# Query section spread out, key and value fills shifted by half a head, feed-forward rows read back earlier, in a fused transformer layer on eight cores

**Profiler page.** The page is one execution under the profiler, slowest core; times in us unless marked ns, Lnnn a source line. Parts: engine busy times, 40 slices in busy tenths (PEclk is TensorE's granted clock), DMA queues, the critical chain, the costliest instruction groups (busy, mean ns, idle before and its releaser), DMA issues.

```text
span 2247.8 us, 41983 instructions; the slowest of 8 cores (2233.2 to 2247.8 us)
## 1 busy us (share of the span) xinstructions
PE 2153.4 (96%) x13596; PEld 1127.4 (50%) x13596; DVE 1405.7 (63%) x2001; ACT 1321.2 (59%) x1603; POOL 121.7 (5%) x230
## 2 busy tenths in 40 slices
PE   3999889999999999999999999999998899999998
PEld 2554434677777775444444444444443344444443
DVE  6872523788888886777777777777765543322221
ACT  3772311777888776777777777777623355322220
POOL 0000110000000000000000000000001000000000
PEclk9999999999999999999999999999999999999999
DMA  9976896788878856998998998988739977955551
GB/s 270 281 199 133 191 197 178 265 289 294 308 282 290 299 208 238 323 310 295 309 310 292 312 309 296 314 303 298 232 89 254 292 261 259 323 202 202 205 203 51
DMA packets 88142, 571.11 MB, mean 254 GB/s; under 512 B 10050, under 2 KB 10050, under 8 KB 25474
## 3 DMA queue, kind: packets, MB, share of 16 engines
q1 hardware_dynamic: 56482, 384.13, 50.0%
q0 software_dynamic: 31456, 184.30, 27.4%
HBM read 547.42 MB, written 48.23 MB: 265 GB/s over the span
## 4 chain that ended last, share of the span: by engine, by line
PE 87%; DMA 6%; DVE 4%; issue 2%; ACT 1%; DVEq 0%; POOL 0%; ACTq 0%; SPq 0%; POOLq 0%
PE pp L1223 34%; PE pp L1347 14%; PE pp L1093 6%; PE pp L1337 5%; PE pp L1178 4%; PE pp L1065 4%; PE pp L1128 4%; PE pp L1124 4%; PE pp L1153 3%; PE pp L1285 3%; DMA aos<-aob 2%; PE pp L1151 2%; DMA xr<-xk 1%; DVE accTw L656 1%; PE pp L1356 1%
## 5 line engine op out<-in xcount | busy, mean ns | idle before, releaser
L497 ACT ACTIVATE ptile<-pp 128x512 bf16<-128x512 f32 (+3 forms) x576 | 305.6, 561 | 120.4 <-PE pp L1157 72.3
L1223 PE MATMUL pp<-xqfm,tw 128*128 128x512 f16 x1024 | 241.9, 379 | 0.1
L1223 PE MATMUL pp<-tsum,ws 128*128 128x512 f16 x1024 | 241.9, 379 | 0.0
L1223 PE MATMUL pp<-xqfm,ws 128*128 128x512 f16 x1024 | 231.6, 379 | 0.0
L554 ACT ACTIVATE td2i<-dst,thr 128x2048 int16<-128x2048 f32 x48 | 96.1, 2002 | 209.7 <-PE pp L1347 165.8
L1178 PE MATMUL pp<-vg,ptile 128*128 128x129 bf16 x2112 | 213.4, 220 | 0.2 <-ACT ptile L497 0.2
L656 DVE TENSOR_REDUCE accTw<-svr 128x1 f32<-128x1024 f32 x160 | 193.4, 1209 | 0.0
L1178 PEld LDWEIGHTS pp<-vg,ptile 128*128 128x128 bf16 x2112 | 152.6, 98 | 61.9 <-issue 4.5
L924 DVE TENSOR_SCALAR td<-td2i 128x2048 bf16<-128x2048 int16 x48 | 33.2, 693 | 216.2 <-ACT td2i L554 216.2
L1347 PE MATMUL pp<-hqa,td 128*128 128x512 bf16 x748 | 163.4, 379 | 1.7 <-DVE hst L997 1.7
L537 ACT ACTIVATE twi<-gst,thr 128x2048 int16<-128x2048 f32 x62 | 124.1, 2002 | 69.3 <-PE pp L1223 69.3
(11 more groups left out here) (189 smaller groups left out, 3429.7 us busy)
## 6 DMA issues: line engine op xcount, KB each, us to landing
gst<-wgt SPq DMA_DIRECT2D x64, 1024.0 KB, 7.6
ust<-wut SPq DMA_DIRECT2D x64, 1024.0 KB, 9.0
dst<-wdt SPq DMA_DIRECT2D x64, 1024.0 KB, 5.8
sgb<-wdt POOLq DMA_DIRECT2D x58, 1024.0 KB, 7.3
svr<-wgt SPq DMA_DIRECT2D x52, 1024.0 KB, 7.1
ssr<-wut POOLq DMA_DIRECT2D x36, 1024.0 KB, 7.2
xr<-xk SPq DMA_DIRECT2D x32, 1024.0 KB, 7.5
hs<-hst POOLq DMA_DIRECT2D x30, 1024.0 KB, 7.5
```

Source lines behind the costliest of these rows:

```text
L497: e.activation(out=ptile[:, n % 4, q0:512], in_=banks[3 + n % 3][:, q0:512], func=AF.Exp, scale=SCALE, bias=EXPB).then_inc(ex_s, 1)
L1223: mm = e.matmul(out=banks[bank_no], lhsT=weights[:, fc, :], rhs=tokens[:, :, fc, :], start=(start and fc == 0), stop=(fc == 7), skip_group ...
```

**Starting point.**

- time, median of 3 runs: 2251.76 us (2251.28 to 2251.76)
- the profiled execution's own time: 2249.34 us
- its span, slowest core (7): 2247.8 us
- spans of the eight cores: 2233.2 to 2247.8 us
- granted TensorE clock, mean of each core: 0.992 to 0.996
- TensorE (PE) matmul busy: 2153.4 us, 96%
- VectorE (DVE), ScalarE (ACT), GpSimd (POOL) busy: 1405.7, 1321.2, 121.7 us
- DMA: 571.11 MB, mean 254 GB/s
- chain that ended last: PE 87%, DMA 6%, DVE 4%, issue 2%, ACT 1%

**Computes.**

```python
xn = layernorm(x)                                   # x: 2 x 4096 x 2048, float32
q = xn @ w_dq.T @ w_uq.T                            # through 1536, 16 heads of 128
k, v = split(xn @ w_dkv.T @ w_ukv.T)                # through 512
attn = softmax(causal(q @ k.T / sqrt(128))) @ v @ w_out.T
# weight_quant: s = max(mean(|w|), 1e-5); clip(round(w / s), -1, 1) * s
# act_quant:    t = 127 / max(max|x| of the token, 1e-5); clip(round(x * t), -128, 127) / t
bitlinear = lambda a, w: act_quant(a) @ weight_quant(w).T
ffn = bitlinear(silu(bitlinear(xn, w_gate)) * bitlinear(xn, w_up), w_down)   # hidden size 8192
return x + attn + ffn
```

**Patch.**

- The 32 tiles: the bias of a tile is computed in the round of its own statistics for the first 7 tiles instead of 3, and the copies of the transposed tiles out of PSUM come 1 round behind for tiles 0 to 7, then 2 and 3 (before: 3 throughout). The loads of the four compression weight blocks begin after the fourth tile has landed (before: one after each of the first four). No weight sums are taken in this section (before: four blocks on ScalarE).
- The query section: five places for the weight blocks (before four), the first five of which are requested during the tiles. The own tokens are worked on at blocks 1, 2, 4, 5, 7, 8, 10 and 11, their loads and stores go through SyncE's queue, and twelve blocks of weight sums go through three places (before: eight through four). One quarter of the key and value weights is loaded here and the other three during attention; before, all four quarters were loaded here.
- Attention: 8 items are built ahead of head 0. Head h builds its own second half and the first half of head h + 1, so the last head builds its own second half. In it two small products for the weight scales stand as items among the rest, and the first ternary weights are made there.
- The gate and up rows 0 and 1 are loaded before attention ends. The read-back of hidden rows has eight places instead of four, and the first four pairs are requested when the last gate and up rows have been converted. The output projection's results have four places instead of two.

The diff, cut to its core:

```diff
@@ -44,27 +44,34 @@
...
 def items_of(h):
-    fl = [f for j in range(8) for f in (("k", h + 1, j), ("v", h + 1, j))] if h + 1 < HN else []
-    return fl[:3] + [("o", h - 1, 0)] + fl[3:] if h >= 1 else fl
-
-
-FIRST_ITEMS = [f for j in range(8) for f in (("k", 0, j), ("v", 0, j))]
+    fl = [f for j in range(4, 8) for f in (("k", h, j), ("v", h, j))]
+    if h >= 1:
+        fl = fl[:3] + [("o", h - 1, 0)] + fl[3:]
+    if h == HN - 1:
+        return fl[:5] + [("s", h, 0)] + fl[5:6] + [("s", h, 1)] + fl[6:]
+    return fl + [f for j in range(4) for f in (("k", h + 1, j), ("v", h + 1, j))]
+
+
+FIRST_ITEMS = [f for j in range(4) for f in (("k", 0, j), ("v", 0, j))]
...
-NF, NU, NV, NS = 4, 8, 80, 42
-NG = 3 * FH - NF - NU - NV - NS
-V_FIRST, S_FIRST, G_FIRST = NF + NU, NF + NU + NV, NF + NU + NV + NS
+NU, NV, NS = 12, 80, 42
+NG = 3 * FH - NU - NV - NS
+V_FIRST, S_FIRST, G_FIRST = NU, NU + NV, NU + NV + NS
 V_RING, S_RING = 4, 2
 V_AFTER = (1, 2, 4, 5, 7, 8, 10, 11, 13, 14, 15)
...
+LAG = 7
+EVAC_AT = [j + (1 if j < 8 else 2 if j < 12 else 3) for j in range(NKC)]
+OWN_AT = [1 + 3 * it // 2 for it in range(8)]
 
...
-H_SLOT = [(p + 2) % 4 if p < 22 else p % 2 for p in range(FH // 2 - 2)]
+H_SLOT = [4 + p if p < 4 else (p + 2) % 4 if p < 22 else p % 2 for p in range(FH // 2 - 2)]
...
-        e.wait_ge(xn_s, NKC)
-        for it in range(NQT):
-            if it >= 2:
+
+        def load_own(it):
+            if it < 2:
+                e.wait_ge(xn_s, NKC - 5 + it)
+            else:
                 e.wait_ge(xqn_s, it - 1)
             e.dma_start(out=xo[:, it % 2, :], in_=xk_d[it * 128:(it + 1) * 128, :]).then_inc(xo_ld[it % 2], 16)
+
+        def store_own(it):
+            e.wait_ge(xt_v, 2 * (it + 1))
+            e.dma_start(out=xqs_d[it], in_=xqf[:, it % 2, :, :].rearrange("p f c -> p (f c)")
+                        ).then_inc(xqs_o[it % 2], 16)
+
+        def load_sum(u):
+            if u == 0:
+                e.wait_ge(xn_s, NKC)
+            elif u == 1:
+                e.wait_ge(dkv_mm, NKC)
+            elif u >= 3:
+                e.wait_ge(p_u, u - 2)
+            e.dma_start(out=usum[u % 3][:], in_=scale_blocks[u]).then_inc(p_in[u % 3], 16)
+
+        load_own(0)
+        load_own(1)
+        for u in range(3):
+            load_sum(u)
+        load_own(2)
+        load_own(3)
+        for it in range(4, NQT):
+            load_own(it)
+            store_own(it - 4)
+        for it in range(4, NQT):
+            load_sum(it - 1)
+            store_own(it)
+        for u in range(7, NU):
+            load_sum(u)
...
+            if b == NV - 6:
+                e.wait_ge(kv_ev, ITEM_NO["v", 11, 7])
+                load_gate(0)
+                load_up(0)
...
-            if p == 0:
+            if p in (0, 1):
+                e.wait_ge(hs_o[p], 16)
+                e.wait_ge(gt_s, FH - 3 + p)
+            elif p in (2, 3):
+                e.wait_ge(hs_o[p - 2], 32)
+                e.wait_ge(ut_s, FH - 5 + p)
+            elif p == 4:
                 e.wait_ge(hs_o[0], 16 * 15)
                 e.wait_ge(hs_o[1], 16 * 15)
                 e.wait_ge(h_v, FH)
-            elif p == 1:
+            elif p == 5:
                 e.wait_ge(hx_t, 1)
                 e.wait_ge(hm_v, FH)
-            elif p in (2, 3):
-                e.wait_ge(hq_v, 2 * (p - 1))
+            elif p in (6, 7):
+                e.wait_ge(hq_v, 2 * (p - 5))
             else:
...
-            e.wait_ge(x_in[cc], 16)
+            if cc == 0:
+                e.wait_ge(x_in[3], 16)
             e.dma_start(out=wdkv[:, cc, :, :].rearrange("p f c -> p (f c)"), in_=wdkv_d[cc]).then_inc(wk_in[cc], 16)
...
-        for j in range(NF):
-            e.wait_ge(xn_s, 5 * j + 5)
-            if j >= 2:
-                e.wait_ge(p_f, j - 1)
-            e.dma_start(out=(sfa, sfb)[j % 2][:], in_=scale_blocks[j]).then_inc(f_in[j % 2], 16)
-        e.wait_ge(p_f, NF)
-        for n in range(4):
-            e.dma_start(out=wring[:, n, :], in_=wdq_d[n]).then_inc(wr_in[n], 16)
-        for n in range(4, QCD + FD):
-            e.wait_ge(qp_mm, 2 * (n - 3))
+        def load_query_weight(n):
+            if n < 5:
+                e.wait_ge(xn_s, 20 + 2 * n)
+            else:
+                e.wait_ge(qp_mm, 2 * (n - 4))
             if n < QCD:
-                e.dma_start(out=wring[:, n % 4, :], in_=wdq_d[n]).then_inc(wr_in[n % 4], 16)
+                e.dma_start(out=wring[n % 5][:], in_=wdq_d[n]).then_inc(wr_in[n % 5], 16)
             else:
-                e.dma_start(out=wring[:, n % 4, 0:1536], in_=wuq_d[n - QCD]).then_inc(wr_in[n % 4], 16)
-            if 9 <= n < 9 + NQT:
-                it = n - 9
-                e.wait_ge(xt_v, 2 * (it + 1))
-                e.dma_start(out=xqs_d[it], in_=xqf[:, it % 2, :, :].rearrange("p f c -> p (f c)")
-                            ).then_inc(xqs_o[it % 2], 16)
-            if n in (5, 8, 14, 17):
-                cc = (5, 8, 14, 17).index(n)
-                if cc == 2:
-                    e.wait_ge(xqn_s, NQT)
-                e.dma_start(out=wukv[:, cc, :], in_=wukv_d[cc * 128:(cc + 1) * 128, :]).then_inc(wu_c, 16)
+                e.dma_start(out=wring[n % 5][:, 0:1536], in_=wuq_d[n - QCD]).then_inc(wr_in[n % 5], 16)
+
+        def load_kv_weight(p):
+            e.dma_start(out=wukv[:, p, :, :, :].rearrange("p u g c -> p (u g c)"), in_=wukv_d[p]).then_inc(wu_c[p], 16)
+
+        for n in range(QCD + FD):
+            load_query_weight(n)
+            if n == 10:
+                e.wait_ge(xn_s, NKC)
+                load_kv_weight(0)
...
+            if b in (4, 14, 24):
+                load_kv_weight(1 + b // 10)
...
-            if i < 3 or 4 <= i <= NKC:
-                j = i if i < 3 else i - 1
+            if i != LAG and i <= NKC:
...
-            if i >= 3:
-                j = i - 3
+            if i in EVAC_AT:
+                j = EVAC_AT.index(i)
...
-            if 2 <= n < NQT + 2:
-                own_scale(n - 2)
+            if n in OWN_AT:
+                own_scale(OWN_AT.index(n))
             q_evac(n, 0)
-            if 2 <= n < NQT + 2:
-                own_round(n - 2)
+            if n in OWN_AT:
+                own_round(OWN_AT.index(n))
             q_evac(n, 1)
-            if 4 <= n < NQT + 4:
-                own_evac(n - 4)
+            if n - 2 in OWN_AT:
+                own_evac(OWN_AT.index(n - 2))
         for n in range(QCD, QCD + FD):
             q_evac(n, 0)
             q_evac(n, 1)
+            if n - 2 in OWN_AT:
+                own_evac(OWN_AT.index(n - 2))
...
+                if f == ("v", HN - 1, 4):
+                    weight_scales()
+                elif f == ("s", HN - 1, 1):
+                    weight_thresholds()
+                    tern_first(0, 0)
+                elif f == ("v", HN - 1, 6):
+                    tern_first(0, 1)
+                elif f == ("k", HN - 1, 7):
+                    scale_diagonal()
...
-            if oc >= 2:
-                e.wait_ge(ao_o[oc % 2], 16 * (oc // 2))
-            e.tensor_copy(out=aob[:, oc % 2, :], in_=pp[(oc + 1) % 2][:]).then_inc(ao_v, 1)
+            if oc >= 4:
+                e.wait_ge(ao_o[oc % 4], 16 * (oc // 4))
+            e.tensor_copy(out=aob[oc % 4][:], in_=pp[(oc + 1) % 2][:]).then_inc(ao_v, 1)
...
-        e.wait_ge(dkv_s, NKC)
...
+                else:
+                    e.wait_ge(dkv_s, NKC - 3 + i)
...
-                if h == HN - 1:
-                    scale_step(t)
+                if h == HN - 1 and t == 27:
+                    scale_rows()
```

More of the change, by code:

```diff
@@ L132, in build_nc @@
     wdkv = at("wdkv", [128, KVCD, FD, 128], BF16, 164)
-    wring = at("wring", [128, 4, D], BF16, 180)
+    wring = tuple(at("wring%d" % i, [128, D], BF16, kb) for i, kb in enumerate((180, 184, 188, 192, 40)))
     xo = at("xo", [128, 2, D], F32, 60)
-    sfa, sfb = at("sfa", [128, D], F32, 180), at("sfb", [128, D], F32, 188)
     xnq = at("xnq", [128, D], F32, 92)
@@ L139, in build_nc @@
     xqf = at("xqf", [128, 2, FD, 128], F16, 196)
-    sring = at("sring", [128, 4, D], F32, 108)
+    usum = tuple(at("usum%d" % i, [128, D], F32, kb) for i, kb in enumerate((52, 164, 172)))
     svr = at("svr", [128, V_RING, D], F32, 108)
@@ L164, in build_nc @@
     hst = at("hst", [128, 4, NQ], F32, 140)
-    hpair = tuple(at("hpair%d" % i, [128, 2, NQ], F32, kb) for i, kb in enumerate((140, 148, 108, 116)))
+    hpair = tuple(at("hpair%d" % i, [128, 2, NQ], F32, kb) for i, kb in enumerate((140, 148, 108, 116, 40, 48, 56, 64)))
     drow = at("drow", [128, NQ], F32, 0.5)
@@ L170, in build_nc @@
     dgd = at("dgd", [128, 8, 128], F32, 128)
-    aob = at("aob", [128, 2, NQ], BF16, 132)
+    aob = tuple(at("aob%d" % i, [128, NQ], BF16, kb) for i, kb in enumerate((132, 134, 128, 130)))
     td1 = at("td1", [128, 2, 4, 4, 128], BF16, 158)
@@ L193, in build_nc @@
     x_in = tuple(sem("x_in%d" % i) for i in range(XR))
```

(137 more changed lines are left out.)

35 lines of the change are left out of this document (13 added, 22 removed).

**After the run.** Run time went down by 1.4%.

| | before | after |
|---|---|---|
| time, median | 2251.76 us (2251.28 to 2252.16) | 2218.61 us (2218.52 to 2221.15) |
| ratio to before | | 0.9856, 95% interval 0.9839 to 0.9873 |
| profiled execution: time, span of the slowest core | 2249.34, 2247.8 us | 2218.62, 2217.1 us |
| spans of the eight cores | 2233.2 to 2247.8 us | 2210.7 to 2217.1 us |
| PE matmul busy | 2153.4 us | 2135.6 us (187 matmul records are missing) |

The kernel is 33.2 us faster, 1.4%. In the runs further down some executions of the kernel before were disturbed, which makes several intervals wide; the lengths of sections are from the traces. The ratios under Experiments are to the kernel before run again beside each change.

A forecast was written before the change was run, and what follows sets the result against it. TensorE was taken to set the span, busy for all but 94.4 of 2247.8 us. Gains of 12 + 3 + 15 + 5 + 4 = 39 us, less 2 for small new waits, gave 2215 us, range 2198 to 2235.

The forecast's parts named there:

- the query section: Query section: TensorE's waits of 8.5 us for the own tokens' copy and 7.4 us for a weight block shrink; 15 us counted.
- the output projection: Output projection: of 13.0 us waits for the attention results' copies, the longest, 7.3 us, stays; the other places save 4 us.
- the tiles: Tiles: with copies one round behind, the first projection begins at about 31 us instead of some 45; 12 us counted.
- attention: Attention: 8 of 16 items ahead of head 0, about 0.88 us each, move into the last head; 5 us.
- The reason: Query section: stores, key and value weights and sums crowd the queue; 6 MB of these weights leave, own work is spread.
- the weight sums: Tiles: four weight sums of 1.99 us on ScalarE go from this section; about 3 us more.
- the 2 us set aside for small waits: Whole kernel: 2 us taken off the summed gain of 39 us for small new waits.

**Why the prediction was right, and where its steps were not.**

The forecast was 2215 us, 37 us less than before; measured were 2218.6 us, 33.2 less. The main cause was named rightly: in the query section TensorE no longer waits. What was summed up for the other sections held less well, and that the total came within 4 us is partly luck: on the slowest core the query section and the output projection gave 4.8 and 2.0 us more than forecast, the tiles and attention 5.7 and 6.8 us less.

**Main cause: the query section, 14.0 us on the mean core and 19.8 on the slowest.** Before, TensorE waited there 8.5 us for the copy of an own token tile and 7.4 us for a weight block, and ran at a mean granted clock of 0.74 for the 20 us around the second wait. The section took 186.1 to 196.0 us on the eight cores. After, it takes 175.9 to 176.2 on all of them, with the two waits gone and the clock at 1.00. TensorE's own work there is some 173.0 us, so about 3 us of waits are left. The prediction put 15 us on it, which was right for the mean core; the slowest core, which sets the time, had more to lose and gained 19.8 us.

**The reason was half right.** The prediction said that stores, key and value weights and sums crowd the queue. It counted on 6 MB of weights leaving, so on less to load. But the section moves more bytes after than before, 37.4 MB against 34.5, in less time. With the schedule put back (own tokens at eight blocks in a row, their stores behind the weight blocks, four places) and the smaller set of weights kept, the section took 200.0 us, 24.0 more than the changed kernel. That is more than the 14.0 us gained. The twelve blocks of sums stayed, from the section's start on, and it moved 37.9 MB; that this made the excess is argued, not run. With all the weights back in and the schedule kept, it took 189.8 us, 13.8 more. So with twelve blocks of sums in the section both are needed: the schedule, and the room that the weights left. No run had fewer sums, or took only the weights out of the kernel before, so what less volume would have given the old schedule is open. Of the schedule, the stores' place alone is worth 10.4 us, the spacing of the own work 5.8 us, the fifth place for the weights nothing (176.0 us with four). Put back together they cost 24.0 us, more than the 16.2 of their sum. The kernel before with the stores alone moved gained 3.9 us in the section on the mean core and 6.7 on the slowest.

How a store stops TensorE is read from the rows. In the kernel before, VectorE had copied the first own tile at 227.3 us, but its store stood in GpSimd's program behind the wait for a query block: it was requested at 232.71 us, and landed 22.04 us later. There are only two places for own tiles, so VectorE's copy of tile n waits for the store of tile n - 2, and TensorE's transposes and the query copies wait behind it. VectorE's copies of the first and the third tile:

```profile
226.06 1.28 DVE L630 CAST xqf<-pp 128x1024 f16<-128x1024 bf16 x2
...
254.91 1.29 DVE L630 CAST xqf<-pp 128x1024 f16<-128x1024 bf16 x2 [13.17 <-DMA xqs<-xqf]
```

In the changed kernel the first copy ends at 209.71 us and its store is requested by SyncE at 209.78. The eight stores' size and median time to landing are, in the changed kernel, and then in it with the stores alone put back into GpSimd's queue:

```profile
xqs<-xqf SPq DMA_DIRECT2D x8, 512.0 KB, 8.9
```

```profile
xqs<-xqf POOLq DMA_DIRECT2D x8, 512.0 KB, 14.2
```

The longest take 15.9 and 22.5 us. The Trainium skill, page "DMA: Bandwidth & Descriptors", section "Queues, rings and completion order", says that each DMA engine serves the queues that have work for it in turn, and changes from one to the next only after a whole packet. No run here shows single packets; what the runs show is that the same stores land sooner from the other queue. But the queue alone does not set the time, for in the kernel before the median was 11.6 us, and with only the stores moved it was 12.1 us.

**Tiles: the step that failed.** The prediction held that the first projection stood behind VectorE's late copy of the fourth tile, and that copying one round behind would save 12 us, with 3 more for the weight sums. The start did move, from 45.3 to 34.9 us on the mean core, but the section gained only 8.0 us, where 15 were forecast. With the bias and the copies put back to their old order (copies three rounds behind), the start was 39.7 us and the end 3.0 us earlier than in the changed kernel. So the new order costs 3 us. It ties the engines into a ring around the eighth tile, where the bias too falls one round behind: VectorE waits 3.8 us for transposes, ScalarE 5.0 us for VectorE's statistics, TensorE 3.1 us for the normalised tile. TensorE is then busy for 14.88 of 20 us at a mean clock of 0.91, where it is busy for 19.66 at 1.00 with the copies three rounds behind. What gave the gain is an edit that the prediction did not count: all compression weights are requested after the fourth tile instead of one after each of the first four. Put back, with the copies three rounds behind in both, it moved the start from 39.7 to 46.4 us and the end by 6.7 us: with the weights' loads among those of the tiles, VectorE's statistics of the fifth tile began at 29.84 instead of 23.65 us. Some 4 us are left between that kernel's end (183.2 us) and the kernel before (187.6 us); in these lie the weight sums, for which the prediction had 3, and other small edits that were not run alone.

**Attention: right in the part, wrong in the sum.** The prediction gave 5 us to the eight items that move from ahead of head 0 into the last head. With these items alone moved back, the work ahead of head 0 and attention took 506.3 us instead of 502.1, so the shift is worth 4.2 us there. Some 3 us are left of it behind gate and up: at the end of the fuller last head TensorE waits 2.4 us for the gate's scale row, and on six of the eight cores the granted clock then falls (0.83 in a stretch of 10 us) and gate and up take 773.9 to 774.1 us instead of 772.4. With the items back there is no such wait, and gate and up take 772.4 to 772.6 us on all cores.

The two sections together took 502.8 us before and 502.1 after, so other parts of the change cost them some 3.6 us. The last head also took in the weight scales as items and VectorE's first ternary weights; even with the items moved back it took 27.1 us instead of 25.3 on the mean core, 1.8 us more. The key and value weights that are now loaded beside attention account for about another 1 us: with the items moved back heads 1 to 14 took 431.3 us together, before 430.2; in the changed kernel they took 431.9, and 430.2 again with all these weights loaded in the query section. Where the rest arose was not settled. That some such cost would come was in the 2 us set aside for small waits, but not its size.

**Output projection: right.** 4 us were forecast from four places for the results, and the longest wait, 7.3 us, was said to stay. The section gained 4.3 us on the mean core and 6.0 on the slowest, and the 7.3 us is the one wait that is left of four. Before, VectorE's copies of the results waited 40.1 us for the stores that empty their two places; after, that wait is gone, as it should be if the places made the gain. No run split the four places from the earlier hidden rows.

**What to carry to other kernels.**

In this kernel it paid to request a small store that guards a buffer of two places as soon as its data is there, by an engine whose program does not wait for something else first (10.4 us in the section); then look at how far apart the users of that buffer stand. Before moving a copy earlier, look whether it makes one engine wait for another that waits for it: an earlier start of the first product says little about the end of its section. Where the cores differ, as by 10 us in one section here, a fix of the waits is worth its gain on the slowest core, not on the mean.

**What was not expected of the hardware.**

A DMA share near 1.0 did not stop TensorE: in the changed kernel it is 1.00 to 1.03 from 280 to 340 us with TensorE busy for at least 19.89 of each 20 us, while with 3 MB more in SBUF in the same section TensorE waits 11.8 us for weight blocks. The same transfer, 0.5 MB from SBUF to memory, took between 3.0 and 25.7 us to land on the slowest cores of these runs, by its queue and by what else was moving. Requesting 2 MB of weights (in SBUF) after the fourth token tile, and not among the first four, moved the end of the tiles by 6.7 us.
